# Where the attention residual is added: identity matmuls on TensorE, or an addition on VectorE

## The edit

The two identity matmuls `residual(t)` are gone, and so is ScalarE's copy of the new x from PSUM. `project_out(0, t)` now starts its region of the bank, and for the first block it stands ahead of the turned projection's second half. VectorE adds the bank to x in SBUF, and takes the statistics from x there; for the second block it does so ahead of the third hidden pair's `uh`, where it took the statistics ahead of the fourth's before.

```diff
-            def residual(t):
-                if t == 1:
-                    e.wait_ge(ln_sem[2]["bn_done"], 1)
-                e.matmul(ps[:, X_BANK, D * t:D * t + D], ident[:], x[:, t, :], start=t == 0, stop=False,
-                         skip_group_check=True)
-
             def project_out(gp, t):
                 e.wait_ge(a["at_done"], gp + 1)
                 if gp == 0:
                     e.wait_ge(wo_in, 16)
+                    e.wait_ge(a["exp_done"], HQ)
+                    if t == 1:
+                        e.wait_ge(a["x_done"], 1)
                 mm = e.matmul(ps[:, X_BANK, D * t:D * t + D], at[:, gp, P * t:P * t + P], wo[:, gp, :],
-                              start=False, stop=gp == 1, skip_group_check=True)
+                              start=gp == 0, stop=gp == 1, skip_group_check=True)
...
             turn_heads(1)
+            project_out(0, 0)
             for k in range(KD):
                 project_turned(1, k)
-            residual(0)
-            project_out(0, 0)
             project_out(1, 0)
             hidden_pair(1, 0)
-            residual(1)
             hidden_pair(1, 1)
             project_out(0, 1)
             hidden_pair(1, 2)
...
-            e.wait_ge(a["wo_done"], NT)
-            e.wait_ge(ln_sem[2]["bn_done"], NT)
-            e.activation(x[:], halves(ps[:, X_BANK, :]), ACT.Copy).then_inc(a["x_done"], 1)
...
-                        e.wait_ge(a["x_done"], 1)
+                        e.wait_ge(a["x_done"], NT)
...
-            def stats_out(t):
+            def add_attention(t):
                 e.wait_ge(a["wo_done"], t + 1)
-                e.bn_stats(bn[:, t, :], ps[:, X_BANK, D * t:D * t + D]).then_inc(ln_sem[2]["bn_done"], 1)
+                e.tensor_tensor(x[:, t, :], ps[:, X_BANK, D * t:D * t + D], x[:, t, :], ALU.add).then_inc(a["x_done"], 1)
+                e.wait_ge(a["x_done"], t + 1)
+                stats(2, t)
 
             inputs_low(1)
-            stats_out(0)
+            add_attention(0)
             for pair in range(NPAIR):
+                if pair == 2:
+                    add_attention(1)
                 if pair == NPAIR - 1:
-                    stats_out(1)
                     moments(2)
                     least_squares(2)
                 hidden_high(1, pair)
```

## What the kernel has to compute

```python
x = hidden                                      # (8, 256, 256), one batch element per core
x = x + 0.5 * ffn(layernorm(x), W_fc, W_proj)
x = x + attn(layernorm(x), Wq, Wk, Wv, Wo)      # 16 heads of 16, 4 kv heads, RoPE on half
x = x + 0.5 * ffn(layernorm(x), W_fc, W_proj)

def ffn(x, W_fc, W_proj):
    h = square(relu(x @ ternary(W_fc).T))       # 256 -> 1024
    return rms_norm(h) @ ternary(W_proj).T      # 1024 -> 256
```

## The kernel as it stood

| what | before |
|---|---|
| time, median of 3 runs (lowest, highest) | 73.94 us (73.87, 80.33) |
| time of the profiled execution; its span on the slowest core | 73.89 us; 72.0 us |
| spans of the 8 cores | 70.8 to 72.0 us |
| busy share of the span: PE, PEld, DVE, ACT, POOL | 87%, 69%, 66%, 63%, 26% |
| chain that ended last, shares: PE, ACT, DVE | 61%, 16%, 14% |
| granted clock of TensorE, 50.0 to 69.4 us | 1.00 |
| PE busy in 58.4 to 63.5 us; in 63.5 to 67.2 us | 5.10 of 5.10 us; 3.70 of 3.70 us |
| one hidden pair on ACT: Relu, Square | 0.60 us, 0.63 us |
| one hidden pair on DVE: uh, ul | 0.43 us, 0.69 us |

### One profiled run, no edit

One profiled execution on the slowest core, in us unless ns is written; L12 is line 12 of the kernel. 1 busy time (PEld: TensorE's weight loads), 2 busy tenths in 40 slices (PEclk: granted clock), 3 DMA queues, 4 the chain that ended last, 5 costly groups with the idle time before them and its releaser, 6 DMA issues.

```text
span 72.0 us, 1673 instructions; the slowest of 8 cores (70.8 to 72.0 us)
## 1 busy us (share of the span) xinstructions
PE 62.9 (87%) x664; PEld 50.0 (69%) x664; DVE 47.5 (66%) x119; ACT 45.4 (63%) x92; POOL 18.6 (26%) x27
## 2 busy tenths in 40 slices
PE   1983497999999998978999999999999799999940
PEld 0320423988899897956879959868667699999930
DVE  4979759999989858288499643929005060888550
ACT  5161979479999923778989865766831417995000
POOL 5902406477443630305249200000000000000210
PEclk9999755589999999999999999999999999999999
DMA  1897998200000000000000000000000000000004
GB/s 7 271 132 246 322 344 263 99 0 9 0 0 0 0 14 0 0 0 5 0 0 0 0 0 9 0 0 0 0 0 0 9 0 0 0 0 9 0 1 145
DMA packets 2023, 3.39 MB, mean 47 GB/s; under 512 B 352, under 2 KB 608, under 8 KB 2016
## 3 DMA queue, kind: packets, MB, share of 16 engines
q1 hardware_dynamic: 2016, 3.29, 16.4%
HBM read 3.03 MB, written 0.26 MB: 46 GB/s over the span
## 4 chain that ended last, share of the span: by engine, by line
PE 61%; ACT 16%; DVE 14%; DMA 4%; issue 2%; DVEq 0%
PE ps L263 8%; PE ps L275 7%; PE ps L415 6%; PE ps L434 6%; PE ps L391 5%; PE ps L406 5%; DMA wfc<-w_fc 4%; ACT u L555 4%; ACT uh L557 3%; ACT r L553 3%; PE ps L340 3%; PE ps L465 3%; PE ps L370 3%; PE ps L480 2%; ACT prob L542 2%; DVE ul L740 2%
## 5 line engine op out<-in xcount | busy, mean ns | idle before, releaser
L891 POOL TENSOR_TENSOR w<-prob,w_signed 128x512 fp32r<-128x512 bf16 x8 | 9.3, 1161 | 11.9 <-DVE prob L722 11.9
L836 DVE TENSOR_REDUCE nmax<-ps 128x2 fp32r<-128x512 f32 x16 | 10.1, 683 | 2.4 <-PE ps L391 2.4
L622 ACT ACTIVATE prob<-ps 128x512 f32<-128x512 f32 x16 | 9.0, 598 | 2.9 <-PE ps L415 2.9
L896 POOL TENSOR_TENSOR gain<-ms,neg_half 128x2 f32<-128x2 f32 x2 | 1.4, 714 | 28.8 <-DVE on_diag L750 28.8
L275 PE MATMUL ps<-w,uh 128*128 128x256 f32 x32 | 8.4, 301 | 0.2 <-DVE ul L740 0.2
L263 PE MATMUL ps<-xh,w 128*128 128x256 f32 x32 | 8.4, 346 | 0.0
L218 PE MATMUL ps<-filler 128*128 128x512 bf16 x16 | 6.5, 536 | 1.4 <-DVE filler L764 1.4
L275 PE MATMUL ps<-w,ul 128*128 128x256 f32 x32 | 7.7, 278 | 0.0
L553 ACT ACTIVATE r<-ps 128x512 f32<-128x512 f32 x8 | 4.7, 592 | 3.6 <-PE ps L263 3.3
L263 PE MATMUL ps<-xl,w 128*128 128x256 f32 x32 | 6.8, 296 | 0.0
L740 DVE TENSOR_TENSOR ul<-u,uh 128x512 fp32r<-128x512 f32 x8 | 6.3, 786 | 0.7 <-ACT uh L557 0.3
(11 more groups left out here) (100 smaller groups left out, 129.0 us busy)
## 6 DMA issues: line engine op xcount, KB each, us to landing
wfc<-w_fc SPq DMA_DIRECT2D x4, 256.0 KB, 5.6
wproj<-w_proj SPq DMA_DIRECT2D x4, 256.0 KB, 7.2
wqkv<-w_qkv SPq DMA_DIRECT2D x1, 384.0 KB, 8.4
x<-hidden SPq DMA_DIRECT2D x1, 256.0 KB, 3.3
wo<-w_o SPq DMA_DIRECT2D x1, 256.0 KB, 7.4
y<-x SPq DMA_DIRECT2D x2, 128.0 KB, 1.8
rope_sb<-rope SPq DMA_DIRECT2D x1, 16.0 KB, 7.7
```

The lines of the kernel that those rows point to most:

```text
L622: e.activation(prob[:, :, w, :], halves(ps[:, ST_BANK[w % NST], :]), ACT.Exp, scale=HD ** -0.5).then_inc(a["exp_done"], 1)
L836: e.tensor_reduce(nmax[:, hp, t, :], halves(ps[:, MAX_BANK[m % NMAX], :]), AX.X, ALU.max, negate=True).then_inc(a["max_done"], 1)
L891: e.tensor_tensor(chunk_out(c), halves(w_mark[:, c, :]), halves(w_signed[:, c, :]), ALU.mult).then_inc(tern_done, 1)
```

## Forecast, written ahead of the run

The prediction took TensorE as the longest chain from 56.34 us to the final updates. Of its about 0.9 us saving, 0.7 us was to come back: 73.94 - 0.7 = 73.2 us, range 72.8 to 73.7.

## Measured

The kernel now needs 0.92% less time.

| what | before | after |
|---|---|---|
| median (lowest, highest) of 15 runs each, taken side by side | 73.91 us (73.27, 80.33) | 73.27 us (72.72, 78.3) |
| ratio after to before, 95% interval | | 0.9908 [0.988, 0.9936] |
| profiled execution; its span on the slowest core | 73.89 us; 72.0 us | 72.72 us; 70.9 us |
| busy us on the slowest core: PE, DVE, ACT | 62.9, 47.5, 45.4 | 62.4, 48.0, 44.7 |
| granted clock, 50.0 to 69.4 us | 1.00 | 1.00 |

The ratio leaves out slow runs, in which some cores ran longer at a lower granted clock (in the one of 78.3 us two cores at 0.83); the medians and ranges have them in. The change gains 0.9% (0.6% to 1.2%), or 0.68 us of 73.91 (0.47 to 0.89).

What follows compares the result with a forecast made beforehand.

Steps and rivals of the forecast that it cites:

- Only one of the two savings ahead of the first pair counts: Ahead of the first hidden pair: 0.86 us leaves TensorE, but needing xl lets the pair start only 0.45 us earlier.
- The moved part fits the gap: Ahead of the turned projection: half of the output projection's 0.86 us should just fit TensorE's 0.47 us wait for ScalarE's copy.
- The step that failed: Later hidden pairs to the update: ScalarE and VectorE delays leave 0.7 us of TensorE's 0.9 us gain.
- the prediction's own terms for TensorE: Last stretch before the final updates: first pair 0.45 us earlier, second residual's 0.43 us in full; TensorE ends about 0.9 earlier.
- the gain's tie to `ul`: Behind the last hidden pair: ul only 0.3 us earlier, and the gain behind it at about 68.2 us instead of 68.65.
- the pair's price on ScalarE: Later hidden pairs: Relu and Square need 1.23 us plus gaps per pair, so ScalarE holds these pairs back.
- The price of one addition: VectorE's added work: each of two additions takes 0.42 us, estimated from the subtraction of the same shape.
- The slower ending that the prediction named: Final update: additions, waits and statistics delay ul and gain by over 0.6 us; update about 0.3 us later, total 74.2 us.

## Afterwards

### Why the prediction came out right in total, and where a step of it missed

**The main cause.** In the kernel before, TensorE works without a break for the last 12.5 us ahead of the final updates (56.34 to 68.86 us), and the change takes work from it there: the two identity matmuls that put x into the bank (0.43 us each) are gone, and one 0.43 us part of the output projection is moved into a gap. Measured on every core from ScalarE's last copy of `at` to the first final update, the stage fell from 12.96 to 12.09 us, by 0.87. Two things make it up. Putting an identity matmul back between the first and the second hidden pair, where the second block's residual stood, gives 12.51 us: 0.42 us of the gain is lost again. Filling the place ahead of the first hidden pair with its old load gives 12.54 us: 0.45 us is lost. Together that is the 0.87, which leaves nothing for the copy that ScalarE no longer makes. In the kernel before, that copy ended at 66.05 us, 2.84 us ahead of the update.

**Only one of the two savings ahead of the first pair counts (predicted, and shown).** The change takes 0.86 us from there: the residual matmul and the moved part of the output projection, 0.43 us each. The prediction let 0.45 us of it through, as the first pair needs `xl`, the low part of its input, from VectorE; the runs gave 0.45. The two are substitutes: undoing the move in the changed kernel cost 0.01 us (12.10 against 12.09), while the same move made alone in the old kernel gained 0.41 us (12.96 to 12.55). So nearly half of the stage's gain was to be had by moving one call; the total of that kernel was 0.6% below that of the kernel before (0.1% to 1.1%).

**The moved part fits the gap (predicted, and shown).** TensorE waited 0.47 us for the copy of `at`, and the 0.43 us matmul fills that; the turned projection starts 0.44 us after the copy's start, against 0.43 before.

**The step that failed: VectorE and ScalarE give 0.2 us of TensorE's 0.9 back.** The prediction said that ScalarE would hold back the later hidden pairs and that the second addition would lie between the pairs, so that the last `ul` (VectorE's low part of the last hidden pair) would come only 0.3 us earlier, the gain behind it only 0.45 us earlier, and only 0.7 us would be left. Next to nothing was given back: the prediction's own terms for TensorE are 0.45 and 0.43 us, 0.88 together, and the stage gained 0.87; without both additions the stage is 12.08 us instead of 12.09. Two terms of that step were wrong.

The first is the gain's tie to `ul`. The prediction let the gain move with the last `ul`, but in the kernel before VectorE was idle between the two, waiting for TensorE's sums of squares:

```profile
67.42 0.25 DVE L750 SCALAR_TENSOR_TENSOR on_diag<-ps,ssq_eps,diag_mean 128x32 f32<-128x32 f32 x1 [0.24 <-PE ps L290]
```

That idle time is 0.21 to 0.24 us on all eight cores. So TensorE set the gain's input, and the gain came earlier with TensorE: its start moved from 12.00 to 11.13 us behind the copy of `at` (medians), 0.87 us earlier, while the last `ul` moved from 10.57 to 9.99, by 0.58. The additions delay `ul` by 0.46 us (it starts at 9.52 without them), but the gain comes no later for it. With VectorE's additions left out, the gain's input starts 1.09 us behind the last `ul`, since it waits for TensorE; with them it can start 0.61 us behind it. VectorE thus had 0.48 us of room.

The second is the pair's price on ScalarE. It was put at the sum of its two rows plus gaps, but an operation can start before its predecessor's row has ended. ScalarE's timeline after, core 6:

```profile
59.10 0.60 ACT L548 ACTIVATE r<-ps 128x512 f32<-128x512 f32 x1 [1.39 <-PE ps L263]
59.73 0.63 ACT L550 ACTIVATE u<-r 128x512 f32<-128x512 f32 x1
60.26 0.58 ACT L548 ACTIVATE r<-ps 128x512 f32<-128x512 f32 x1
60.88 0.63 ACT L550 ACTIVATE u<-r 128x512 f32<-128x512 f32 x1
61.42 0.58 ACT L548 ACTIVATE r<-ps 128x512 f32<-128x512 f32 x1
```

Relu starts at 60.26, 0.10 us before the Square ahead of it ends (59.73 + 0.63 = 60.36). A pair comes every 1.16 us and not every 1.23 plus gaps, so that ScalarE has caught up with TensorE's pace (1.37 us a pair with a projection part between) by the fourth pair. The Trainium skill says this in "Perfetto Trace Analysis", section "Optimizing Scalar/DVE Operations": the write-acknowledgement half of an instruction's reported latency overlaps with the next instruction. These traces agree, with 0.10 us on ScalarE, and on VectorE with 0.33 us between the starts of an addition whose row says 0.41 and of the next operation, which doesn't need its result.

The fourth pair's Relu starts 7.08 us behind the copy of `at`, against 7.96 before (medians). That is 0.88 us earlier, as much as TensorE was forecast to gain, so ScalarE holds nothing back there.

**The price of one addition was right.** It was put at 0.42 us from the subtraction of the same shape, and its row says 0.42. The statistics behind it, which wait for its write, start 0.45 us after it. The Trainium skill, "VectorE: DVE Perf Modes", section on the TRN2 errata, gives (N + 151)/0.96 ns for a float32 `tensor_tensor` addition and has checked it at N of 512 and 2048; worked out for N = 256 that is an estimate of 424 ns, and the trace agrees with 0.42 us, though one operand lies in PSUM here.

**How near the feared end was.** The slower ending that the prediction named (VectorE delays the gain, and the gain delays the update) exists: with a third addition put on VectorE in the changed kernel, the gain came 0.30 us later and the update 0.15 us later (12.24 us). The gain had 0.12 to 0.15 us to spare, which the first feed-forward block's rows show. There the update follows the gain's start by 0.81 us on the four cores on which the profile names the gain as its releaser; in the last block of the changed kernel it is 0.94 us on one of these cores, and 0.93 to 0.96 over all eight. The changed kernel, core 6:

```profile
25.57 0.71 POOL L891 TENSOR_TENSOR gain<-ms,neg_half 128x2 f32<-128x2 f32 x1 [0.97 <-DVE on_diag L742]
```

```profile
26.38 0.88 DVE L753 SCALAR_TENSOR_TENSOR x<-ps,gain,x 128x256 f32<-128x256 f32 x2 [0.89 <-POOL gain L891]
```

**The total.** 73.2 us was forecast and 73.27 measured, against 73.91 before. That fits better than the reasoning did: the stage gained 0.87 us where 0.7 was forecast, and the total 0.68 us (0.47 to 0.89). The interval holds both, so the runs don't show that anything of the 0.87 was lost outside the stage. The interval is as wide as it is because the total is that of the slowest of eight cores, and these come to the stage at 54.68 to 55.91 us before and 54.73 to 55.72 us after. That the forecast lies so near the measured total is luck: its 0.7 rests on the loss of 0.2 us that didn't occur.

### What to carry to other kernels

When two savings stand ahead of the same wait, price them together: find the operand that comes next from another engine (here `xl`), and count only what lies above it, since the second saving can be worth next to nothing (0.01 us here). An operation moved to another engine is free as long as that engine's own chain to the end keeps slack. Look for that slack where the engine waits for another one, as VectorE's 0.24 us ahead of the gain's input, and measure what is left by adding one more operation. For an engine that runs operations back to back, take the distance from start to start in the timeline, not the sum of durations.

### What the runs showed of the hardware that was not expected

- Back to back, a row's duration overstates its cost on ScalarE and on VectorE where the next operation doesn't need its result: Relu and Square of 128x512 last 0.58 to 0.60 and 0.63 us and come every 1.16 us, and a float32 addition of 128x256 lasts 0.41 us and delays what follows by 0.33. Where the next one waits for the write, it starts behind the row's end: 0.45 us after the start of an addition of 0.42.
- The releaser that the profile names can be the wrong one when two waits end close together. With a third addition on VectorE the update's row says that it waited for TensorE, but it starts 0.81 us after the gain's start on every core, just the distance that is seen where the gain is named, while undisturbed it is 0.93 to 0.96.
- In these traces TensorE's granted clock stayed at 1.00 (2.4 GHz) from 50 us on, before as after, though the gap of 0.47 us is filled in one and open in the other. It fell below that early on: on the changed kernel's slowest core its mean was 0.78 between 5 and 10 us, where TensorE was busy for 2.73 of 5.00 us, and 0.54, near the lower level of 1.2 GHz, between 10 and 15 us. The cores' arrival at the changed stretch scatters more than the change is worth: with the identity matmul put back between the first two pairs, one core came at 56.69 us, with a granted clock of 1.00 from the start, and the others at 54.78 to 55.92. So the clock is not all of that scatter; its cause wasn't followed up.
